# Third layer's attention: division and output product per token tile, quads in order of batch, scores over three banks with one maximum per block

### What is the reference?

```python
def _L2_xattn_ref(x, ctx, Wq, bq, Wkv, bkv, Wproj, bproj):
    ...
    q = (x @ Wq + bq).reshape(B, N, H, hd).transpose(0, 2, 1, 3)
    kv = (ctx @ Wkv + bkv).reshape(B, K, 2, H, hd).transpose(2, 0, 3, 1, 4)
    k, v = (kv[0], kv[1])
    attn = jnp.einsum('bhnd,bhkd->bhnk', q * SCALE, k)
    attn = jax.nn.softmax(attn, axis=-1)
    out = jnp.einsum('bhnk,bhkd->bhnd', attn, v)
    out = out.transpose(0, 2, 1, 3).reshape(B, N, D)
    return out @ Wproj + bproj
...
    x = x + jnp.tanh(g_xattn[2]) * _L2_xattn_ref(_layernorm(x, axis=-1), ctx_1024, ...)
    x = x + jnp.tanh(g_ffn[2]) * _L2_ffn_ref(_layernorm(x, axis=-1), ...)
```

### What was edited?

- The quads go by batch: all groups of batch 0, then those of batch 1.
- The scores of the four heads use banks 0, 1 and 7 in turn, and DVE takes one 128 x 512 maximum per head in place of one reduction over two banks.
- The heads of all eight pairs are copied to buffers of their own (`OU`). When a batch's groups are there, each tile of 128 tokens is transposed to the token side, divided there by its sums (16 reciprocals per token), transposed back, copied by ACT and multiplied with the output weights in one product; the bias is the first product of that sum. The residual is added tile by tile. `sumrow`, the padded output weights and the four bias products at the start are gone.
- The first batch's tiles are done inside quads 10 to 15, the second batch's after the last quad.
- The spreads (queries or keys laid out for a group) follow a new list, one per quad for quads 0 to 8; in even quads the spread stands ahead of the transposition of the maxima.
- SyncE's load of `sumrow` is gone, and three banks are swapped in the projections and in the router's warm-up products; not shown.

```diff
 
-        OU = [yb[:, 2 * k:2 * k + 2, :].rearrange("p t c -> p (t c)") for k in range(2)]
-        nrec = prob[:, 0, 0:SQ]
+        probs = prob[:].rearrange("p k q -> p (k q)")
+        OU = [probs[:, p * SQ:(p + 1) * SQ] for p in range(B * GROUPS)]
+        ON = [V[:, t * P:(t + 1) * P] for t in range(NT)]
         NWH, NWL = TQ, LQ
         NW_Q, NW_K, NW_V = 0, C, 2 * C
         NW_COLS = [C, C, C]
-        ST_BANK, X_BANK = (2, 3, 6), 5
+        NS_BANK, ST_BANK, X_BANK = (0, 1, 7), (2, 3, 6), 5
+        TILE_BANK, NY_BANK = (5, 5, 0, 1), (5, 5, 7, 5)
 
         hS16, hT16 = (h[:].rearrange("p k q -> p (k q)").bitcast(F16) for h in (hS, hT))
...
@@ -242,7 +243,13 @@
             return u // (2 * QT), (u // QT) % 2, u % QT
 
         def quad(j):
-            return j // (B * QT), (j // QT) % B, j % QT
+            return (j // QT) % GROUPS, j // (GROUPS * QT), j % QT
+
+        SPREADS = [("q", 1), (0, 2), ("q", 2), (0, 3), ("q", 3), (1, 0), (1, 1), (1, 2), (1, 3)]
+
+        def spreads_done(g, b):
+
+            return 9 + g if b else (3, 4, 6, 8)[g]
 
         def wide_weights(a, heads=slice(0, HEADS)):
...
@@ -621,14 +628,15 @@
             def narrow_scores(j, hp):
 
                 g, b, qt = quad(j)
+                u = 4 * j + 2 * hp
                 if hp == 0:
-                    pe.wait_ge(s["n_kf"], 3 if g == 0 else 3 * g + 2 + b)
-                if 2 * j + hp > 0:
-                    pe.wait_ge(s["n_max"], 2 * j + hp)
+                    pe.wait_ge(s["n_kf"], spreads_done(g, b))
+                if u >= 2:
+                    pe.wait_ge(s["n_max"], u - 1)
                 for k in range(2):
                     r = slice((2 * hp + k) * SLOT, (2 * hp + k + 1) * SLOT)
                     q = g * NTOK + b * SQ + qt * P
-                    mm = pe.matmul(bank[k], QS[r, q:q + P], KM[r, (g * B + b) * SK:(g * B + b + 1) * SK],
+                    mm = pe.matmul(bank[NS_BANK[(u + k) % 3]], QS[r, q:q + P], KM[r, (g * B + b) * SK:(g * B + b + 1) * SK],
                                    start=True, stop=True)
                 mm.then_inc(s["n_S"], 1)
 
@@ -660,11 +668,11 @@
 
             def narrow_attend(p, kts, q=slice(0, SQ)):
 
-                g, b = p // B, p % B
+                g, b = p % GROUPS, p // GROUPS
                 for kt in kts:
                     for hh in range(GROUP):
                         mm = pe.matmul(bank[PV_BANK][hh * SLOT:(hh + 1) * SLOT, q], VN(b, kt)[:, g * GROUP + hh, :],
-                                       PT_of(b, hh)[:, kt, q], start=kt == 0, stop=kt == KT - 1, skip_group_check=True)
+                                       PT_of(p % 2, hh)[:, kt, q], start=kt == 0, stop=kt == KT - 1, skip_group_check=True)
                 return mm
 
...
@@ -672,57 +680,71 @@
                 pe.wait_ge(s["n_exp"], 8 * p + 8)
                 if p > 0:
                     pe.wait_ge(s["n_ou"], p)
-                    pe.wait_ge(s["n_rc"], p)
                 narrow_attend(p, range(0, KT // 2))
 
             def attend_second_half(p):
                 narrow_attend(p, range(KT // 2, KT)).then_inc(s["n_PV"], 1)
 
-            def sums_to_rows(p):
-
-                pe.wait_ge(s["n_ou"], p + 1)
-                if p > 0:
-                    pe.wait_ge(s["n_rc"], p)
-                pe.matmul(bank[PV_BANK][:, SQ:2 * SQ], sumrow, OU[p % 2], start=True,
-                          stop=True).then_inc(s["n_sum"], 1)
-
-            def narrow_out_project(p):
-
-                g, b = p // B, p % B
-                pe.wait_ge(s["n_ot"], p + 1)
-                for t in range(b * QT, (b + 1) * QT):
-                    mm = pe.matmul(bank[Y_BANK][:, t * C:(t + 1) * C], OT[:, t * P:(t + 1) * P],
-                                   wo[NARROW][:, g * C:(g + 1) * C], start=False, stop=False, skip_group_check=True)
-                mm.then_inc(s["n_op"], 1)
+            def heads_to_tokens(t, groups):
+
+                b, qt = t // QT, t % QT
+                for g in groups:
+                    mm = pe.transpose(bank[TILE_BANK[t]][:, g * P:(g + 1) * P], OU[b * GROUPS + g][:, qt * P:(qt + 1) * P],
+                                      ident[:])
+                if groups[-1] == GROUPS - 1:
+                    mm.then_inc(s["n_tt"], 1)
+
+            def tokens_to_columns(t):
+                pe.wait_ge(s["n_on"], t + 1)
+                pe.transpose(bank[TILE_BANK[t]][:, 0:P], ON[t], ident[:]).then_inc(s["n_tb"], 1)
+
+            def narrow_out_project(t):
+
+                pe.wait_ge(s["n_ot"], t + 1)
+                y = bank[NY_BANK[t]][:, 0:C]
+                pe.matmul(y, ones[0:1, 0:P], brow[NARROW][:], start=True, stop=False)
+                pe.matmul(y, OT[:, t * P:(t + 1) * P], wo[NARROW], start=False, stop=True).then_inc(s["n_y"], 1)
+
+            def first_batch_out(j):
+
+                t, step = (j - 10) // 3, (j - 10) % 3
+                if step == 0:
+                    if t == 0:
+                        pe.wait_ge(s["n_kf"], 3 + len(SPREADS))
+                        pe.wait_ge(s["n_ou"], GROUPS)
+                    else:
+                        pe.wait_ge(s["s_x"], NARROW_X + t)
+                    heads_to_tokens(t, range(GROUPS))
+                elif step == 1:
+                    tokens_to_columns(t)
+                else:
+                    narrow_out_project(t)
 
             def narrow_slot(j):
 
-                g = quad(j)[0]
                 more = j + 1 < QUADS
-                spreads = {0: 0, 1: "q", 2: 1}
                 if more:
                     narrow_scores(j + 1, 0)
-                if j % 2 == 0 and j >= 4:
-                    sums_to_rows((j - 4) // 2)
-                maxima_to_columns(j)
                 if j % 2 and j >= 3:
                     attend_second_half((j - 3) // 2)
-                if g + 1 < GROUPS and j % 4 in (0, 2):
-                    next_spread(g + 1, spreads[j % 4])
+                if j % 2 == 0 and j < len(SPREADS):
+                    next_spread(j)
+                maxima_to_columns(j)
                 if more:
                     narrow_scores(j + 1, 1)
                 narrow_scores_T(j, 0)
                 if j % 2 == 0 and j >= 2:
                     attend_first_half((j - 2) // 2)
-                if j % 2 and j >= 5:
-                    narrow_out_project((j - 5) // 2)
-                if g + 1 < GROUPS and j % 4 == 1:
-                    next_spread(g + 1, "q")
+                if j % 2 and j < len(SPREADS):
+                    next_spread(j)
+                if j >= 10:
+                    first_batch_out(j)
                 narrow_scores_T(j, 1)
 
-            def next_spread(g, part):
-
-                pe.wait_ge(s["n_kf"], 3 * g + {0: 0, "q": 1, 1: 2}[part])
+            def next_spread(j):
+
+                part, g = SPREADS[j]
+                pe.wait_ge(s["n_kf"], 3 + j)
                 narrow_spread(g, part, X_BANK)
 
             def narrow_attention():
...
@@ -731,38 +753,43 @@
                     narrow_project(r)
                 for b in range(B):
                     narrow_values(b)
-                start_output(NARROW)
+                pe.wait_ge(d_wo[NARROW], 16)
                 pe.wait_ge(d_spread, 16)
-                pe.wait_ge(d_narrow, 48)
+                pe.wait_ge(d_narrow, 32)
+                keep_warm(4, 4)
                 pe.wait_ge(s["n_lo"], 1)
-                narrow_spread(0, 0, 6)
+                narrow_spread(0, 0, 7)
+                narrow_spread(1, 0, 4)
                 transpose_tokens(s["s_xn"], NT * 2 * NARROW, 1, 2)
                 pe.wait_ge(s["n_lo"], 2)
-                narrow_spread(0, 1, 5)
-                keep_warm(1, 2)
+                keep_warm(5, 2)
                 pe.wait_ge(s["s_xl"], NARROW + 1)
                 narrow_project(2)
-                keep_warm(1, 6)
-                pe.wait_ge(s["n_kf"], 1)
+                keep_warm(5, 6)
                 pe.wait_ge(s["n_lo"], 3)
                 narrow_spread(0, "q", 6)
-                keep_warm(4, 2)
+                keep_warm(5, 2)
                 for hp in range(2):
                     narrow_scores(0, hp)
-                    keep_warm(4, 4)
+                    keep_warm(4, 3) if hp else keep_warm(5, 2)
                 for j in range(QUADS):
                     narrow_slot(j)
                 last = GROUPS * B - 1
                 pe.wait_ge(s["n_ou"], last)
-                pe.wait_ge(s["n_rc"], last - 1)
-                narrow_attend(last, range(KT), slice(0, P))
-                sums_to_rows(last - 1)
+                narrow_attend(last, range(KT), slice(0, P)).then_inc(s["n_PV"], 1)
+                for t in (2, 3):
+                    heads_to_tokens(t, range(GROUPS - 1))
                 pe.wait_ge(s["n_exp"], 4 * QUADS)
-                pe.wait_ge(s["n_rc"], last)
+                pe.wait_ge(s["n_ou"], last + 1)
                 narrow_attend(last, range(KT), slice(P, SQ)).then_inc(s["n_PV"], 1)
-                narrow_out_project(last - 1)
```

(166 more changed lines are left out.)

1 line of the change is left out of this document (removed).

### What did one profiled run look like?

The page is one execution under the profiler, slowest core; times in us unless marked ns, Lnnn a source line. Parts: engine busy times, 40 slices in busy tenths (PEclk is TensorE's granted clock), DMA queues, the critical chain, the costliest instruction groups (busy, mean ns, idle before and its releaser), DMA issues.

```text
span 727.6 us, 14806 instructions
## 1 busy us (share of the span) xinstructions
PE 658.7 (91%) x4691; PEld 392.8 (54%) x4691; DVE 490.2 (67%) x1274; ACT 412.7 (57%) x864; POOL 233.5 (32%) x386
## 2 busy tenths in 40 slices
PE   7879999988897999999999978776997999999997
PEld 3446566554593666666544823343463566666545
DVE  5758777855827877887463767864466887888433
ACT  5747777740236777777256046653516777767361
POOL 2434444451002333333257111110252333333242
PEclk9989999999999999999999988978999999999999
DMA  6900000000006000000000200000000000000000
GB/s 210 420 39 0 0 0 0 0 1 1 1 34 244 1 0 0 0 0 0 2 0 0 88 0 1 2 1 1 1 1 0 2 0 0 0 0 0 1 2 14
DMA packets 8348, 19.46 MB, mean 27 GB/s; under 512 B 2676, under 2 KB 4984, under 8 KB 7672
## 3 DMA queue, kind: packets, MB, share of 16 engines
q1 hardware_dynamic: 8312, 18.98, 7.1%
HBM read 18.71 MB, written 0.26 MB: 26 GB/s over the span
## 4 chain that ended last, share of the span: by engine, by line
PE 68%; DVE 15%; issue 5%; POOL 4%; ACT 3%; DMA 3%; SPq 1%; DVEq 0%; POOLq 0%
PE bank L544 12%; PE bank L524 11%; PE bank L478 10%; PE bank L515 4%; PE bank L516 4%; PE bank L919 4%; PE bank L552 3%; PE bank L924 3%; DVE nmax L1348 3%; DMA wst<-in_wv 3%; PE bank L964 2%; PE bank L666 2%; PE bank L934 2%; DVE prob L1362 1%; DVE mscr L1276 1%
## 5 line engine op out<-in xcount | busy, mean ns | idle before, releaser
L372 POOL TENSOR_SCALAR prob<-prob,prec 128x512 f32<-128x512 f32 x192 | 133.0, 693 | 250.7 <-DVE prec L1281 244.5
L1037 ACT ACTIVATE prob<-bank,nmax 128x512 f32<-128x512 f32 x192 | 132.1, 688 | 89.6 <-DVE mscr L1276 88.1
L1276 DVE TENSOR_SCALAR_CACHE_REDUCE mscr<-bank 128x512 bf16<-128x512 f32 x192 | 131.1, 684 | 42.9 <-PE bank L516 40.9
L524 PE MATMUL bank<-ident,prob 128*128 128x128 f32 x768 | 122.5, 282 | 11.9 <-POOL prob L372 11.9
L524 PEld LDWEIGHTS bank<-ident,prob 128*128 128x128 f32 x768 | 85.0, 142 | 68.5 <-issue 41.0
L544 PE MATMUL bank<-PT,V 128*64 128x256 f32 x768 | 104.1, 392 | 3.7 <-DVE OT L1296 2.4
L1286 DVE COPY PT<-bank 128x512 f32<-128x512 f32 x96 | 66.3, 691 | 41.1 <-PE bank L524 39.8
L515 PE MATMUL bank<-LK,TQ 128*128 (+1 forms) x192 | 73.2, 381 | 5.7 <-ACT prob L1037 3.0
L544 PEld LDWEIGHTS bank<-PT,V 128*64 128x64 f32 x768 | 46.8, 136 | 49.3 <-issue 32.7
L516 PE MATMUL bank<-LK,LQ 128*128 (+1 forms) x192 | 73.0, 380 | 0.0
L1043 ACT ACTIVATE PT<-bank 128x512 f32<-128x512 f32 x96 | 56.7, 590 | 10.8 <-PE bank L524 10.8
(11 more groups left out here) (274 smaller groups left out, 1143.4 us busy)
## 6 DMA issues: line engine op xcount, KB each, us to landing
w<-in_w SPq DMA_DIRECT2D x2, 2048.0 KB, 10.8
wst<-in_wv SPq DMA_DIRECT2D x3, 512.0 KB, 6.0
wst<-in_wq SPq DMA_DIRECT2D x3, 512.0 KB, 6.8
wo<-in_wo SPq DMA_DIRECT2D x2, 512.0 KB, 9.0
wg<-in_wg SPq DMA_DIRECT2D x1, 1024.0 KB, 15.7
wu<-in_wu SPq DMA_DIRECT2D x1, 1024.0 KB, 18.5
wd<-in_wd SPq DMA_DIRECT2D x1, 1024.0 KB, 20.1
wst<-in_wk SPq DMA_DIRECT2D x2, 512.0 KB, 10.9
```

Source lines behind the costliest of these rows:

```text
L372: pool.tensor_scalar(prob[:, u % 4, :], prob[:, u % 4, :], prec[:, u:u + 1], 1.0, ALU.mult, ALU.mult).then_inc(s["s_pn"], 1)
L524: mm = pe.transpose(bank[T_BANK[u % 2]][:, kt * P:(kt + 1) * P], prob[:, u % 4, kt * P:(kt + 1) * P], ident[:])
L1037: act.activation(prob[:, u % 4, :], bank[S_BANK[u % 2]][:], ACT.Exp, bias=nmax[:, u:u + 1], scale=SCALES[a], accum_out=psums[:, u:u + 1]). ...
L1276: dve.tensor_scalar(mscr[:, u % 2, :], bank[S_BANK[u % 2]][:], -SCALES[a], None, ALU.mult, ALU.min, accum_out=nmax[:, u:u + 1]).then_inc(s ...
```

### What were the times without the change?

| what | value |
|---|---|
| median of 3 runs | 726.61 us |
| the profiled execution | 729.35 us, span 727.6 us, mean granted PE clock 0.974 |
| PE / DVE / ACT / POOL busy over the span | 91% / 67% / 57% / 32% |
| PE busy by tenths in the five slices from 418 to 509 us | 7 8 7 7 6 |
| maxima of two heads, DVE L1348, x32 | 38.8 us, mean 1213 ns |

### What did the forecast say?

The prediction took each attention quad as bound by a loop through DVE, PE and ACT, not one engine's load. Savings of 5 (body), 4 (tail), 1 (start) and 2 us (low clock) gave 12 us: 714.5 us, range 707 to 722.

### What happened to the run time?

The kernel now needs 0.61% more time.

The changed kernel takes 734.5 us (median of 20 runs, 726.5 to 743.22), the kernel before 728.18 us (median of 20): a ratio of 1.0061, 95% interval 1.0044 to 1.0079. It is slower by 0.6% (the two medians alone are 0.9% apart), where 714.5 us had been forecast. The ratio leaves out the slowest of the 20 runs (743.22 us), which counts as slow. The profiled execution took 730.74 us, 3.8 us less than the median; that of the kernel before took 729.35 us, 1.2 us more than its median. So the traces show a smaller difference than the medians do.

A forecast was written before the change was run, and what follows sets the result against it.

The forecast's parts named there:

- The 1.75 us reciprocal holds up every second quad: Third layer's attention: quad holding the reciprocal costs about 4.74 us, as maxima and next attention product queue behind it.
- The spread of even quads, ahead of the transposition of the maxima, costs 0.5 us in four quads: Attention body: even quads' spread waits for ACT's copy of the previous spread, about 0.5 us in four quads.
- A plain quad is a loop of 3.7 us, and the 15 distances between quads save about 5 us in all: Attention body: 15 quads times (4.32 - 3.7) is 9.3 us, less 2 and 2.5, leaves about 5 us saved.
- The first batch's output adds 2.5 us inside quads 10 to 15: Attention body: eight transpositions and small products added inside quads 10 to 15, costing about 2.5 us.
- The clock moves 1 to 3 us either way: PE's granted clock: another placement of PE's work can move the time 1 to 3 us either way.
- The 2 us allowed for shorter stretches at the low clock: PE's clock: 2 us saved by shorter low-clock stretches once no product waits for a reciprocal.
- The end saves 4 us: Attention's tail: 8.6 us with two serial reciprocals becomes about 4.5 us with token-side division, saving 4 us.
- The start saves 1 us: Attention's start: loses four bias products and one awaited spread, about 1 us saved.
- The strongest way to the other side: Attention: even spreads and first-batch output steps make PE wait 1 us in each of 15 quads, clock low longer: 729 us.
- within 1%: Whole kernel: outcome class of a time within 1% of the kernel before, chance 0.16.

### Why was the prediction wrong?

The main cause of the outcome is the order of the quads by batch with its spreads (a group's keys or queries, laid out by PE and copied by ACT) just in time. A new group of heads is needed every second quad, its keys and queries are spread and copied in the quads just before, the queries last, and PE's program puts the spread of even quads ahead of what the running quad needs. In the first eight quads PE waited 8.6 us for ACT's copies (0.4 us before), its granted clock was 0.64 (0.85 before), and the stretch took 42.1 us (33.5 before). All of PE's waits there together grew by 3.1 us, its busy time by 6.2 us. With the order of quads and spreads put back, the output then all at the end, and all else as changed, the kernel took 715.9 us, ratio 0.9814 (0.9774 to 0.9854) to the kernel before; with the changed order kept and a single spread, the second group's queries, moved ahead of the quads it took 718.9 us, ratio 0.9829 (0.9766 to 0.9893). So it is when the spreads are made that costs, not the order by itself. The full change took 734.5 us, ratio 1.0061 (1.0044 to 1.0079).

Point by point:

- *The 1.75 us reciprocal holds up every second quad, and taking it off is a gain.* Right. The waits for it are gone, and the later seven quads took 28.5 us in place of 33.3 even with the first batch's output inside them. With the old order, and the output all at the end, they took 24.1 us and the end 13.2 us (13.6 in the kernel before). How the gain divides between the reciprocal, the third bank of scores and the end was not tried.
- *The spread of even quads, ahead of the transposition of the maxima, costs 0.5 us in four quads.* The mechanism was right and the size too small: PE waited four times, 5.1 us in all, up to 1.3 us each. With the two statements exchanged (transposition first) the kernel took 726.3 us, 8.2 us less than the changed one.
- *A plain quad is a loop of 3.7 us, and the 15 distances between quads save about 5 us in all.* This is the step that failed: the first eight took 5.3 us each on average, and the 15 took 70.6 us where they had taken 66.8. It left out that a group's first scores now wait for the copy of its queries, which ACT makes only after the third exponential of the quad before PE asks for them (three waits, 3.5 us), and that the clock would fall with such waits. Two of the eight quads took 7.27 us each, the others 4 to 4.9. At a higher clock (0.88) and with 1.5 us of waits for spreads' copies left, none of them by scores, quads did run at 3.6 us: eight of them in 28.7 us with one spread ahead and the even spreads put later.
- *The first batch's output adds 2.5 us inside quads 10 to 15.* Not settled. With the old order and the output all behind the last quad the later seven quads took 4.4 us less than in the changed kernel, but at a clock of 0.95 in place of 0.84, and both things were changed at once.
- *The clock moves 1 to 3 us either way.* Too small. The mean granted clock was 0.954 over the changed kernel's runs without the slowest and 0.971 over the 26 runs of the kernel before that the experiments were measured against. Among those 19 runs of the changed kernel 737.4 us goes with 0.942 and 726.5 us with 0.965, a least-squares slope of 5.1 us for each 0.01; among the 26 of the kernel before it is 3.6 us. So the difference of 0.016 goes with an estimated 6 to 8 us. With 36 products that nothing reads added where PE waits for ACT, and all waits kept, the mean clock was 0.972 and the time 726.8 us in place of 734.5. The level 0.50 of the profile is 1.2 GHz, 1.00 is 2.4 GHz. In the changed kernel's trace the clock stood at 0.50 from 430 to 457 us, with no wait of PE longer than 1.3 us. The 2 us allowed for shorter stretches at the low clock did not come: from 488 to 504 us the mean clock went from 0.72 to 0.60.
- *The end saves 4 us.* Mis-sized: from the last exponential to the last residual it went from 8.6 to 7.5 us. Part of that is the clock: with one spread moved ahead the same steps took 6.1 us (494.67 to 500.75), which is still not the 4.5 us forecast. *The start saves 1 us* was right: 14.4 us in place of 15.5.
- *The strongest way to the other side, even spreads and output steps that hold PE, with the clock low for longer, ends at 729 us.* That is, but for the output steps, what happened. Its time was still 5.5 us short of 734.5. The measured 0.6% slower lies in the class "within 1%", which had been given 16 chances in 100.

The Trainium skill, "TensorE: Matmul & The Clock Gate", Part 1, says "the default state is throttled, and activity releases the throttle". The trace with the added products that nothing reads agrees in the mean: the clock of the first eight quads rose from 0.64 to 0.86. Other rows don't fit it: at the changed kernel's end, from 492 to 504 us, PE was busy for 11.6 of 12 us and the clock stayed at 0.50. The same part, in the section "A second HAM failure mode: psum-queue depth-cycling", says of another kernel that short idles between groups of products made the clock go back and forth. The changed kernel agrees, with waits of PE of at most 1.3 us in its first eight quads and a clock that changed between 0.50 and 1.00 several times from 425 to 510 us.

What stays open: how the 15.6 us between the changed kernel and the one with a spread ahead divide between wait and clock. The runs fit waits that lower the clock and a clock that lengthens the steps between the waits, but none holds one of the two fixed. The added products gave 7.8 us back, with their own price in it, and PE's waits for copies of spreads fell with them from 8.6 to 3.1 us. The traces account for 2.1 us more in the attention, where the medians are 6.3 us apart; no execution at the changed kernel's median was traced. Why the clock fell in one stretch and not in another wasn't settled: with one spread ahead and the even spreads behind the transposition it was 0.88 in the first eight quads and 0.70 in the next seven.

### What carries over to other kernels?

When a loop's order is changed, list for each step the last operand that it needs, and in which slot and behind which instructions of the copying engine that operand is made. Here one operand made a quad earlier was worth 15.6 us in the median, and no scores waited for a copy of queries any more in the first eight quads. Where many short products leave PE with small holes, as here, count the mean granted clock as a term of the sum, by runs of the same kernel at different clocks, and not as noise.

### What did the runs show of the hardware that was not expected?

- A busy PE was no proof of a full clock. At the changed kernel's end, with attention products of 32 columns, transposed scores and transpositions, PE was busy all through two of these three stretches (the ends of its products are modelled) and the clock stayed at 0.50:

```profile
492.00:496.00 4.00, 4.00 (x41) 1.72 (x41) 0.66 (x2) 2.17 (x5) 0.61 (x3) 0.50 0.00 0
496.00:500.00 4.00, 3.62 (x37) 2.04 (x33) 0.64 (x2) 1.69 (x5) 0.00 (x0) 0.50 0.02 4
500.00:504.00 4.00, 4.00 (x58) 3.14 (x54) 0.00 (x0) 1.21 (x3) 0.00 (x0) 0.50 0.00 0
```

- Two maxima of 128 x 512 took 1.29 us one after the other, and one of 128 x 1024 over two banks 1.21 us: a difference of 0.08 us, so halving the block costs DVE little.
- The changed kernel's runs spread over 10.9 us without the slowest (16.7 us with it), those of the kernel before over 7.6 us, and within the changed kernel the time went with the mean clock. So a few runs of it would not have told its time well.
